# GATv2 layers and a mixture-of-experts block: the softmax denominator as a column of ones in the gathered rows

## The chip, the core and the metric

The kernel runs on one core of a Trainium2 chip. The metric is the device time of one execution in microseconds; before the change the median of three runs is 3907.43 us (3906.66 to 3908.99). A profile is one execution, recorded by the hardware. Its engines are PE (matmuls) with PEld (its weight loads), DVE (vector), ACT (scalar), POOL (which sends the indirect transfers) and SP (which sends the other transfers). L879 is line 879 of the kernel.

## What is computed

A graph of 6250 nodes with 256 features and 100000 edges, sorted by target node, goes through two attention layers and then through a mixture of eight experts. What matters here is one attention layer:

```
xl, xr = x @ Wl, x @ Wr
xj = xl[src]                                   # a gathered row per edge
h = leaky_relu(xj + xr[dst] + eattr @ We, 0.2)
logits = h @ att
m = segment_max(logits, dst)
ex = exp(logits - m[dst])
denom = segment_sum(ex, dst)                   # the softmax denominator
out = segment_sum(xj * (ex / denom[dst])[:, None], dst) + b
```

Each node also has an edge to itself. After layer 1 come a batch norm and a PReLU, after layer 2 a batch norm, the residual and a PReLU; then a layer norm, the routing of each node to one expert with limited room, two matmuls per expert, and the sum with the input.

## The kernel before, in words

Nodes lie in 50 blocks of 125, one node per partition; `H` holds per partition and block the running sum of weighted rows, and later the features. Edges come in tiles of 256 (two halves of 128, `u`). A tile meets one block in a step; there are 440 steps in each of the two layers, in an order that the chip works out from the sorted targets. Each engine runs its own list of instructions, a loop with 8 steps in its body (`periods`): the first 8 steps are written out, then come 54 turns, then the last few. The registers with block and tile numbers are loaded anew at the start of every turn. Engines wait for one another by semaphores only. `k` is the turn's step, and each piece works on step `k` minus a lag of 0 to 5, so six steps are under way at once.

The pieces of a step, by line:

- L489/L490 SP: the tile's targets, sent to all partitions, and its edge attributes. L630 POOL: two gathers of 128 rows of `xl` from a table in HBM into `xj`, a ring of 8; it waits for L879 to free a slot.
- L1293 DVE: `ST`, which edge has which target. L913 PE: `xr` and edge weights for each edge. L1303 DVE: adds the gathered rows, into `zs`. Every row has 257 columns: 256 features and a linear part of the logit.
- L704 ACT: relu of `zs`. L1280 DVE: two dot products with the attention vector, which give the negative logits `nlog`.
- L889 PE: spreads `nlog` over the nodes; in layer 0 L893 PE also sums edge attributes. L746 ACT: `mpos`, a large number where an edge does not belong to a node. L1271 DVE: masks and takes the minimum with `old_min`, giving `new_min`. L1274 DVE, layer 0: sum of the attributes.
- L722 ACT: the exponential, whose accumulated sum is `den_t`. L724: `resc`, the factor for what was summed before. L726: `NM`, the new minimum of the block. L729: `DEN = DEN * resc + den_t`. L735: `old_min` of the next step, read from `NM`. L740, layer 0: copies a transposed tile.
- L901 PE: transposes the exponentials; L710 ACT copies them into `Es`. L879 PE: the aggregation, `Es` times `xj`, 256 columns into one PSUM bank. L1255 DVE: `H = H * resc +` that bank; the next L879 waits for it.

ACT's order in a step is L704, L710, L722, L724, L726, L729, L735, L740, L746. DVE's is L1255, L1271, L1274, L1280, L1293, L1280, L1303. PE's is L879, L889, L893, L901, L913, L920 (L893 and L920 in layer 0 only).

Ahead of each loop the features go through two matmuls (L858), whose results ACT copies into `XL` (L688) and SP writes to the table (L474). After it come the edges of each node to itself, which also scale `DEN` (L1353 to L1357), and the statistics of the batch norm over chunks of ten blocks of `H`. A row of the table also serves as the row of the token buffer of the experts, whose last column carries the node's number.

Of the kernel before, what the change touches and what calls it, by code (L numbers as in the profile page):

```python
# [22 lines left out]
ALU = mybir.AluOpType  # L23
# [39 lines left out]
def program(nc, x, src, dst, ea, layers, gate_w, gate_b, w1, b1, w2, b2, out):  # L63
# [7 lines left out]
    G = 2  # L71
# [31 lines left out]
    ea_rows = nc.dram_tensor("ea_rows", (2, ROWS * P), F32, kind="Internal").ap()  # L103
    xl_table = [nc.dram_tensor(f"xl_table{l}", (N, W), F32, kind="Internal").ap() for l in range(2)]
    tok_buf = nc.dram_tensor("tok_buf", (NX * CAP + N, W), F32, kind="Internal").ap()
    me_rows = nc.dram_tensor("me_rows", (2, N), F32, kind="Internal").ap()
    y_tok = nc.dram_tensor("y_tok", (N + len(MT) * P, D), F32, kind="Internal").ap()

    with ExitStack() as ctx:
        def sb(name, shape, dt=F32):  # L110
            return ctx.enter_context(nc.sbuf_tensor(name, shape, dt))
# [4 lines left out]

        H = sb("H", [P, NB, D])
        XR = sb("XR", [P, NB, W])
        XL = sb("XL", [P, NB, W])
        Hn, XRn, XLn = H[0:PB], XR[0:PB, :, 0:D], XL[0:PB, :, 0:D]  # L120
# [19 lines left out]

        Wlr = sb("Wlr", [P, 2, 2 * W])
        WeB = sb("WeB", [P, 2, W])
        att_relu = sb("att_relu", [P, D])
# [9 lines left out]
        XJ = 8  # L153
        xj = sb("xj", [P, XJ, G, W])
        dst_b = sb("dst_b", [P, 4, TE])
# [13 lines left out]
        resc = sb("resc", [P, 4])  # L169
        den_t = sb("den_t", [P, 4])  # L170
        NM = sb("NM", [P, NB])
# [59 lines left out]
        w2_sb = carve(XRf, 2 * FC * D).rearrange("p (s f d) -> p s f d", s=2, f=FC)  # L231
        tok = carve(XRf, len(MT) * W).rearrange("p (m d) -> p m d", m=len(MT))
        y_sb = carve(XRf, len(MT) * D).rearrange("p (m d) -> p m d", m=len(MT))
# [18 lines left out]
        tok_id = [carve(xjf, len(MT), I32) for _ in range(2)]  # L252
        step_src = xjf[:, 4 * G * W:4 * G * W + SG * G * P].rearrange("p (c u e) -> p c u e", c=SG, u=G)
        zf = zs[:, :, :, :].rearrange("p s g w -> p (s g w)")
# [15 lines left out]
        b2B = Wlr[:, :, :].rearrange("p c w -> p (c w)")  # L270
        zero_rows = mpos[:, 0:2, :].rearrange("p s e -> p (s e)")[:, 0:W]
        XR_zero = Srow[0:1, :, :, :].rearrange("p s g e -> p (s g e)")[:, 0:W].unsqueeze(1).to_broadcast([1, NB, W])
# [61 lines left out]
        s_sT, s_sT_out = sem("s_sT"), sem("s_sT_out")  # L334
        s_den = sem("s_den")
        s_old = sem("s_old")
# [74 lines left out]
        def _(sp):  # L411
# [38 lines left out]
            for l, (Wl, Wr, We, att_d, b_d, g_d, beta_d, a_d) in enumerate(layers):  # L450
# [61 lines left out]
            cleared = 0  # L512
            for buf, width, R in ((tok_buf, W, NX * CAP), (y_tok, D, N)):
# [59 lines left out]
        def _(pool):  # L573
# [27 lines left out]
            def staged_copy(feats, k, j):  # L601
                g.tensor_copy(staged[0:PB, j:j + 1, :], feats[0:PB, bass.ds(k, 1), 0:D]).then_inc(s_staged, 1)

# [7 lines left out]
            for l in range(2):  # L611
                base = l * STEPS
                for c in range(CH):
                    if l:
                        with pool.Fori(0, CB // 2) as turn:
                            pool.wait_ge(s_feat, turn + (c * (CB // 2) + 1))
                            for j in range(2):
                                slot_free(turn * 2 + (c * CB + j), s_tp, NB)
                                staged_copy(H, turn * 2 + (c * CB + j), j)
                    pool.wait_ge(s_staged, l * NB + (c + 1) * CB)  # L620

                    g.memset(chunk(Hn, c), 0.0).then_inc(s_cleared, 1)
# [37 lines left out]
        def _(act):  # L660
# [7 lines left out]
            for l in range(2):  # L668
                base = l * STEPS
                if l == 0:  # L670
                    act.wait_ge(s_edges_out, 16 * 6)
                    act.wait_ge(s_src_out, 32)
                    act.wait_ge(s_stairs, 1)

                for k, j in blocks_by_chunk(act, l):
# [8 lines left out]
                    if live(k, 1, NB):  # L684
                        s = (j - 1) % 2
                        act.wait_ge(s_lin, l * NB + k)
                        act.sem_inc(s_tick)
                        a.activation(XL[0:PB, bass.ds(k - 1, 1), :], ps[0:PB, 2 * s:2 * s + 1, 0:W], ACT.Copy).then_inc(s_xl, 1)  # L688

# [4 lines left out]
                for k, j in periods(act, STEPS, UN, LAG):  # L694
# [16 lines left out]
                    if live(k, 3, STEPS):  # L711
# [5 lines left out]
                        if reused(k, 3, 4) or l:  # L717
                            act.wait_ge(s_acc, base + k - 6)
                        if reused(k, 3, 1):
                            act.wait_ge(s_den, base + k - 3)  # L720
                        act.sem_inc(s_tick)
                        a.activation(ETs[0:PB, s, :], mk[0:PB, s, :], ACT.Exp, bias=new_min[0:PB, q:q + 1], scale=-1.0,  # L722
                                     accum_out=den_t[0:PB, q:q + 1]).then_inc(s_num, 1)
                        a.activation(resc[0:PB, q:q + 1], old_min[0:PB, q:q + 1], ACT.Exp, bias=new_min[0:PB, q:q + 1],  # L724
                                     scale=-1.0).then_inc(s_et, 1)
                        a.activation(NM[0:PB, bass.ds(b_, 1)], new_min[0:PB, q:q + 1], ACT.Copy).then_inc(s_nm, 1)  # L726
                        act.wait_ge(s_et, base + k - 2)
                        act.sem_inc(s_tick)
                        a.activation(DEN[0:PB, bass.ds(b_, 1)], DEN[0:PB, bass.ds(b_, 1)], ACT.Identity, bias=den_t[0:PB, q:q + 1],  # L729
                                     scale=resc[0:PB, q:q + 1]).then_inc(s_den, 1)  # L730
                    if live(k, 3, STEPS) and live(k, 2, STEPS):
# [75 lines left out]
        def _(pe):  # L807
# [33 lines left out]
            for l in range(2):  # L841
# [30 lines left out]
                for k, j in periods(pe, STEPS, UN, LAG):  # L872
                    if live(k, 4, STEPS):
# [4 lines left out]
                        for u in range(G):  # L878
                            mm = t.matmul(ps[0:PB, 6, 0:D], Es[:, s, u, :], xj[:, r, u, 0:D], start=u == 0, stop=u == G - 1)  # L879
                        mm.then_inc(s_agg, 1)  # L880
# [142 lines left out]
        def _(dve):  # L1023
# [162 lines left out]
            for l in range(2):  # L1186
# [38 lines left out]
                v.memset(old_min[:, 0:1], START)  # L1225
                v.memset(DEN[:, :], 0.0)
                if l == 0:
# [8 lines left out]
                for k, j in periods(dve, STEPS, UN, LAG):  # L1236
# [10 lines left out]
                    if live(k, 5, STEPS):  # L1247
# [4 lines left out]
                        if reused(k, 5, 1):  # L1252
                            dve.wait_ge(s_acc, base + k - 5)
                        dve.sem_inc(s_tick)
                        v.scalar_tensor_tensor(H[0:PB, bass.ds(b_, 1), :].rearrange("p o d -> p (o d)"), H[0:PB, bass.ds(b_, 1), :].rearrange("p o d -> p (o d)"),  # L1255
                                               resc[0:PB, r:r + 1], ps[0:PB, 6, 0:D], ALU.mult, ALU.add).then_inc(s_acc, 1)
                    if live(k, 3, STEPS):
# [38 lines left out]
                    if live(k, 1, STEPS):  # L1296
# [303 lines left out]
```

## Time and profile before

| | |
|---|---|
| median of three runs | 3907.43 us |
| the profiled execution | 3910.88 us, span 3908.7 us |
| PE busy | 3428.4 us, 88% |
| DVE busy | 2963.4 us, 76% |
| ACT busy | 2630.5 us, 67% |
| POOL busy | 1918.1 us, 49% |

```profile
## 2 busy tenths in 40 slices
PE   3899999999999999786999999999999734499994
DVE  4488888888888888875999999999999878221112
ACT  1388888888888888524888888888888523111210
PEclk9999999999999999898999999999999965699997
```

Each digit is the busy share in one fortieth of the span, 97.7 us. The first loop of edge steps fills the slices 3 to 16, the second the slices 19 to 31; what lies between them is the end of layer 1 and the start of layer 2, and the last slices are the experts. A busy share doesn't say which engine sets the pace; that is read from who waits for whom.

### The profile page before, as it was taken

To read this page: it belongs to the slowest core of one execution; us is meant where nothing else is said; L and a number is where in the kernel's file an instruction comes from. 1 tells how busy PE (TensorE), PEld (TensorE's weight loads), DVE (VectorE), ACT (ScalarE), POOL (GpSimd) and SP (SyncE) were. 2 spreads that over 40 slices of the span, in tenths; PEclk is the share of its full clock that TensorE was granted. 3 is DMA by queue.
4 is the path that set the end of the run, shared out by engine and by line. 5 is a ranking of instruction groups with operands and counts; after the bars stand their busy time and mean duration, and the time that the engine had idled before them with its cause. 6 is when DMAs were issued, how large, how long until landed. Compare 5 with 4: busy or idle time off the path is not lost.

```text
span 3908.7 us, 96982 instructions
## 1 busy us (share of the span) xinstructions
PE 3428.4 (88%) x18582; PEld 2724.0 (70%) x18583; DVE 2963.4 (76%) x9953; ACT 2630.5 (67%) x9033; POOL 1918.1 (49%) x1958
## 2 busy tenths in 40 slices
PE   3899999999999999786999999999999734499994
PEld 3688888888888888475777777777777424366662
DVE  4488888888888888875999999999999878221112
ACT  1388888888888888524888888888888523111210
POOL 1166666666666664024777677776777023311110
PEclk9999999999999999898999999999999965699997
DMA  5255555555555554005555555555655091321215
GB/s 135 73 132 128 128 128 127 127 127 128 127 127 128 127 127 106 11 1 137 146 143 143 142 143 143 142 144 142 143 144 142 12 207 44 90 75 61 81 54 142
DMA packets 306982, 449.91 MB, mean 115 GB/s; under 512 B 53204, under 2 KB 244869, under 8 KB 306922
## 3 DMA queue, kind: packets, MB, share of 16 engines
q0 software_dynamic: 94336, 246.64, 25.9%
q1 hardware_dynamic: 212586, 202.64, 21.4%
q14 instruction: 44, 0.36, 0.0%
q8 instruction: 16, 0.26, 0.0%
HBM read 399.01 MB, written 49.76 MB: 115 GB/s over the span
## 4 chain that ended last, share of the span: by engine, by line
PE 19%; ACT 13%; issue 9%; DVE 6%; ACTq 2%; DVEq 1%; SPq 1%; DMA 1%; POOL 1%; POOLq 0%
PE ps L1009 6%; PE ps L999 5%; ACT ETs L722 4%; PE ps L879 3%; ACT Es L710 3%; ACT zs L704 2%; PE ps L913 2%; PE ps L889 2%; ACT resc L724 1%; ACT old_min L735 1%; ACT mpos L746 1%; ACTq L698 1%; DVE zs L1280 1%; POOL tok_buf L644 1%; DVE H L1464 1%
## 5 line engine op out<-in xcount | busy, mean ns | idle before, releaser
L630 POOL DMA_INDIRECT xj<-xl_table,src_step x1760 | 1697.2, 964 | 919.5 <-PE ps L879 557.0
L879 PE MATMUL ps<-xj,Es 128*125 128x256 f32 x3520 | 936.9, 388 | 62.7 <-ACT Es L710 61.0
L913 PE MATMUL ps<-XR,ST 128*128 x3520 | 926.5, 386 | 52.0 <-DVE ST L1293 33.2
L1280 DVE CUSTOM_DVE_ANT_0 zs<-zs,att_relu 128x256 f32<-128x256 f32 x1760 | 844.9, 480 | 11.5 <-ACT zs L704 9.6
L879 PEld LDWEIGHTS ps<-xj,Es 128*125 128x125 f32 x3520 | 599.2, 187 | 213.2 <-DVE H L1255 64.9
L913 PEld LDWEIGHTS ps<-XR,ST 128*128 128x128 f32 x3520 | 602.5, 191 | 121.8 <-issue 71.1
L1303 DVE TENSOR_TENSOR zs<-xj,ps 128x514 f32<-128x514 f32 x880 | 602.9, 685 | 11.4 <-PE ps L913 4.1
L704 ACT ACTIVATE zs<-zs 128x512 f32<-128x512 f32 x880 | 545.5, 620 | 88.7 <-issue 80.2
L889 PEld LDWEIGHTS ps<-ident,nlog 128*125 128x125 f32 x3520 | 457.5, 186 | 194.5 <-DVE nlog L1280 146.9
L889 PE MATMUL ps<-ident,nlog 128*125 128x128 f32 x3520 | 575.6, 286 | 6.8 <-DVE nlog L1280 6.1
L1271 DVE CUSTOM_DVE_ANT_0 mk<-mpos,ps,old_min 125x256 f32<-125x256 f32 x880 | 422.9, 481 | 148.9 <-PE ps L893 124.6
L722 ACT ACTIVATE ETs<-mk,new_min 125x256 f32<-125x256 f32 x880 | 447.0, 508 | 129.1 <-DVE new_min L1271 108.5
L1255 DVE SCALAR_TENSOR_TENSOR H<-H,resc,ps 125x256 f32 x880 | 421.0, 478 | 89.5 <-issue 64.1
L729 ACT ACTIVATE DEN<-DEN,den_t,resc x880 | 340.1, 386 | 77.2
L746 ACT ACTIVATE mpos<-ST 125x256 f32<-125x256 f32 x880 | 353.8, 402 | 34.7 <-DVE ST L1293 34.7
L802 ACT ACTIVATE XL<-ps,b1T 128x489 f32<-128x489 f32 (+1 forms) x128 | 85.5, 668 | 389.4 <-PE ps L999 389.4
L901 PE MATMUL ps<-ident,ETs 125*128 125x125 f32 x1760 | 347.5, 279 | 0.0
L1293 DVE TENSOR_SCALAR ST<-dst_b,node_id 125x256 f32<-125x256 f32 x880 | 317.6, 361 | 30.4 <-DMA ST<-ea_rows 30.1
L710 ACT ACTIVATE Es<-ps 128x250 f32<-128x250 f32 x880 | 319.6, 363 | 4.5 <-PE ps L901 2.1
L655 POOL DMA_INDIRECT y_tok<-XR,xj x64 | 61.8, 966 | 411.4 <-DVE XR L1516 377.3
L724 ACT ACTIVATE resc<-old_min,new_min 125x1 f32<-125x1 f32 x880 | 245.2, 279 | 0.0
L901 PEld LDWEIGHTS ps<-ident,ETs 125*128 125x128 f32 x1760 | 236.0, 162 | 0.3 <-ACT ETs L722 0.2
(241 smaller groups left out, 4347.2 us busy)
## 6 DMA issues: line engine op xcount, KB each, us to landing
dst_b<-dst_rows SPq DMA_DIRECT2D x880, 128.0 KB
xj<-xl_table,src_step POOLq DMA_INDIRECT x1760
XR<-in_L_ffn_w SPq DMA_DIRECT2D x16, 1024.0 KB, 7.7
ST<-ea_rows SPq DMA_DIRECT2D x880, 2.0 KB
xl_table<-XL SPq DMA_DIRECT2D x10, 1124.4 KB
tok_buf<-mpos SPq DMA_DIRECT2D x1, 7838.5 KB
XR<-tok_buf SPq DMA_DIRECT2D x8, 899.5 KB
y_tok<-mpos SPq DMA_DIRECT2D x1, 6144.0 KB
```

The lines of the kernel that those rows point to most:

```text
L630: g.indirect_dma_start(xj[:, s, u, :], None, xl_table[l], bass.IndirectOffsetOnAxis(src_step[:, u, k:k + 1], 0)).then_inc(s_xj[s], 16)
L704: a.activation(zs[:, s, :, 0:D], zs[:, s, :, 0:D], ACT.Relu).then_inc(s_relu, 1)
L710: a.activation(Es[:, s, :, :], ps[:, 5, 0:G * PB].rearrange("p (g n) -> p g n", g=G), ACT.Copy).then_inc(s_e, 1)
L722: a.activation(ETs[0:PB, s, :], mk[0:PB, s, :], ACT.Exp, bias=new_min[0:PB, q:q + 1], scale=-1.0, accum_out=den_t[0:PB, q:q + 1]).then_inc ...
L879: mm = t.matmul(ps[0:PB, 6, 0:D], Es[:, s, u, :], xj[:, r, u, 0:D], start=u == 0, stop=u == G - 1)
L889: mm = t.matmul(ps[0:PB, 4, u * P:(u + 1) * P], nlog[:, r, u:u + 1].to_broadcast([P, PB]), ident[:, :], start=True, stop=True)
L901: mm = t.transpose(ps[:, 5, u * PB:(u + 1) * PB], ETs[0:PB, s, u * P:(u + 1) * P], ident[0:PB, 0:PB])
L913: mm = t.matmul(ps[:, 2 * s + u, 0:W], ST[:, r, u * P:(u + 1) * P], XR[:, bass.ds(blocks[j], 1), :].rearrange("p o w -> p (o w)"), start=T ...
L1255: v.scalar_tensor_tensor(H[0:PB, bass.ds(b_, 1), :].rearrange("p o d -> p (o d)"), H[0:PB, bass.ds(b_, 1), :].rearrange("p o d -> p (o d)" ...
L1271: v.tensor_tensor_reduce(mk[0:PB, s, :], mpos[0:PB, r, :], ps[0:PB, 4, 0:TE], 1.0, old_min[0:PB, r:r + 1], ALU.add, ALU.min, new_min[0:PB, ...
L1280: return v.tensor_tensor_reduce(zs[:, s, u, 0:D], zs[:, s, u, 0:D], att_relu[:, :], 1.0, zs[:, s, u, D:W], ALU.mult, ALU.add, nlog[:, r, u ...
L1303: v.tensor_tensor(zs[:, s, :, :], xj[:, r, :, :], ps[:, 2 * s:2 * s + 2, 0:W], ALU.add).then_inc(s_zs, 1)
```

## The change

The rows become 258 columns wide (`WT`): the last column is one for every node. It is written once into `XL`, goes into the table, and comes with each gathered row. The aggregation (L879) then sums the exponentials themselves in its last column, and the update of `H` (L1255), now of `HD` with 258 columns per block, rescales and adds that column with the others. The exponential no longer gives an accumulated sum, and L729 is gone; `DEN` is copied out of `HD` after the loop. `WeB`, the edge weights, has no tile of its own any more but lies in the last slot of `xj`, so POOL waits for the rows made from it before the gathers. The core of the diff (`H` is now a view of `HD`; DVE's other reads of `xj` and `XL` name 257 of the 258 columns):

```diff
+    WT = D + 2
-    xl_table = [nc.dram_tensor(f"xl_table{l}", (N, W), F32, kind="Internal").ap() for l in range(2)]
-    tok_buf = nc.dram_tensor("tok_buf", (NX * CAP + N, W), F32, kind="Internal").ap()
+    xl_table = [nc.dram_tensor(f"xl_table{l}", (N, WT), F32, kind="Internal").ap() for l in range(2)]
+    tok_buf = nc.dram_tensor("tok_buf", (NX * CAP + N, WT), F32, kind="Internal").ap()
-        H = sb("H", [P, NB, D])
+        HD = sb("HD", [P, NB, WT])
+        H = HD[:, :, 0:D]
-        XL = sb("XL", [P, NB, W])
+        XL = sb("XL", [P, NB, WT])
-        WeB = sb("WeB", [P, 2, W])
-        xj = sb("xj", [P, XJ, G, W])
+        xj = sb("xj", [P, XJ, G, WT])
+        WeB = xj[:, XJ - 1, :, 0:W]
-        den_t = sb("den_t", [P, 4])
...
+                sp.wait_ge(s_one, 1)
                 xl_v = xl_table[l].rearrange("(b p) w -> p b w", p=PB)
...
-                    g.memset(chunk(Hn, c), 0.0).then_inc(s_cleared, 1)
+                    g.memset(chunk(HD[0:PB], c), 0.0).then_inc(s_cleared, 1)
                 pool.wait_ge(s_step_idx, 1)
                 pool.wait_ge(s_table, 32 * CH * (l + 1))
+                pool.wait_ge(s_we, 16 + 32 * (l + 1))
...
                     act.wait_ge(s_stairs, 1)
+                    act.wait_ge(s_consts, 1)
+                    a.activation(XL[0:PB, :, W:WT], ones[0:PB, 0:NB].unsqueeze(2), ACT.Copy).then_inc(s_one, 1)
...
-                        if reused(k, 3, 1):
-                            act.wait_ge(s_den, base + k - 3)
                         act.sem_inc(s_tick)
-                        a.activation(ETs[0:PB, s, :], mk[0:PB, s, :], ACT.Exp, bias=new_min[0:PB, q:q + 1], scale=-1.0,
-                                     accum_out=den_t[0:PB, q:q + 1]).then_inc(s_num, 1)
+                        a.activation(ETs[0:PB, s, :], mk[0:PB, s, :], ACT.Exp, bias=new_min[0:PB, q:q + 1], scale=-1.0).then_inc(s_num, 1)
...
-                        act.wait_ge(s_et, base + k - 2)
-                        act.sem_inc(s_tick)
-                        a.activation(DEN[0:PB, bass.ds(b_, 1)], DEN[0:PB, bass.ds(b_, 1)], ACT.Identity, bias=den_t[0:PB, q:q + 1],
-                                     scale=resc[0:PB, q:q + 1]).then_inc(s_den, 1)
...
-                            mm = t.matmul(ps[0:PB, 6, 0:D], Es[:, s, u, :], xj[:, r, u, 0:D], start=u == 0, stop=u == G - 1)
+                            mm = t.matmul(ps[0:PB, 6, 0:WT], Es[:, s, u, :], xj[:, r, u, :], start=u == 0, stop=u == G - 1)
...
-                v.memset(DEN[:, :], 0.0)
...
-                        v.scalar_tensor_tensor(H[0:PB, bass.ds(b_, 1), :].rearrange("p o d -> p (o d)"), H[0:PB, bass.ds(b_, 1), :].rearrange("p o d -> p (o d)"),
-                                               resc[0:PB, r:r + 1], ps[0:PB, 6, 0:D], ALU.mult, ALU.add).then_inc(s_acc, 1)
+                        v.scalar_tensor_tensor(HD[0:PB, bass.ds(b_, 1), :].rearrange("p o d -> p (o d)"), HD[0:PB, bass.ds(b_, 1), :].rearrange("p o d -> p (o d)"),
+                                               resc[0:PB, r:r + 1], ps[0:PB, 6, 0:WT], ALU.mult, ALU.add).then_inc(s_acc, 1)
...
-                        v.tensor_tensor(zs[:, s, :, :], xj[:, r, :, :], ps[:, 2 * s:2 * s + 2, 0:W], ALU.add).then_inc(s_zs, 1)
+                        v.tensor_tensor(zs[:, s, :, :], xj[:, r, :, 0:W], ps[:, 2 * s:2 * s + 2, 0:W], ALU.add).then_inc(s_zs, 1)
...
-                dve.wait_ge(s_den, base + STEPS)
+                v.tensor_copy(DEN[0:PB, :], HD[0:PB, :, W])
```

## Rows read from the trace of the kernel before

**Rows 1.** The page, busy us (share of the span) and instructions of each engine.

```profile
PE 3428.4 (88%) x18582; PEld 2724.0 (70%) x18583; DVE 2963.4 (76%) x9953; ACT 2630.5 (67%) x9033; POOL 1918.1 (49%) x1958
```

**Rows 2.** Line 1271 alone in 300:1500 and 2000:3000: ns min/median/max, first and last start.

```profile
L1271 DVE CUSTOM_DVE_ANT_0 mk<-mpos,ps,old_min x386: 479/481/483, 300.0 to 1498.9; 125x256 f32<-125x256 f32 x193
...
L1271 DVE CUSTOM_DVE_ANT_0 mk<-mpos,ps,old_min x360: 479/481/484, 2000.6 to 2997.6; 125x256 f32<-125x256 f32 x180
```

**Rows 3.** Timeline, steady step of layer 1, DVE and PE: start, length, [idle before, releaser].

```profile
2411.07 0.48 DVE L1271 CUSTOM_DVE_ANT_0 mk<-mpos,ps,old_min 125x256 f32<-125x256 f32 x1
...
2412.68 0.51 PEld L889 LDWEIGHTS ps<-ident,nlog 128*125 128x125 f32 x4 [0.28 <-DVE nlog L1280]
2412.69 0.70 PE L889 MATMUL ps<-ident,nlog 128*125 128x128 f32 x4
...
2413.15 0.47 DVE L1255 SCALAR_TENSOR_TENSOR H<-H,resc,ps 125x256 f32 x1
...
2413.67 0.48 DVE L1271 CUSTOM_DVE_ANT_0 mk<-mpos,ps,old_min 125x256 f32<-125x256 f32 x1
```

**Rows 4.** Timeline, the same step on ACT.

```profile
2411.70 0.51 ACT L722 ACTIVATE ETs<-mk,new_min 125x256 f32<-125x256 f32 x1
2412.11 0.19 ACT L722 ACTIVATION_READ_ACCUMULATOR ETs<-mk,new_min 125x1 f32 x1
2412.20 0.28 ACT L724 ACTIVATE resc<-old_min,new_min 125x1 f32<-125x1 f32 x1
2412.39 0.19 ACT L726 ACTIVATE NM<-new_min 125x1 f32 x1
2412.66 0.39 ACT L729 ACTIVATE DEN<-DEN,den_t,resc  x1
2412.96 0.18 ACT L735 ACTIVATE old_min<-NM 125x1 f32 x1
```

**Rows 5.** Timeline, a turn of the loop in layer 1.

```profile
2415.27 0.39 ACT L729 ACTIVATE DEN<-DEN,den_t,resc  x1
...
2416.43 0.48 DVE L1255 SCALAR_TENSOR_TENSOR H<-H,resc,ps 125x256 f32 x1 [0.56 <-issue]
2416.88 0.63 ACT L704 ACTIVATE zs<-zs 128x512 f32<-128x512 f32 x1 [0.82 <-issue]
2416.90 0.48 DVE L1271 CUSTOM_DVE_ANT_0 mk<-mpos,ps,old_min 125x256 f32<-125x256 f32 x1
...
2417.54 0.54 DVE L1280 CUSTOM_DVE_ANT_0 zs<-zs,att_relu 128x256 f32<-128x256 f32 x1 [0.15 <-ACT zs L704]
...
2417.91 1.12 PE L879 MATMUL ps<-xj,Es 128*125 128x256 f32 x4 [0.80 <-ACT Es L710]
```

**Rows 6.** Timeline of layer 0, a steady step's minimum, then a turn.

```profile
804.27 0.48 DVE L1271 CUSTOM_DVE_ANT_0 mk<-mpos,ps,old_min 125x256 f32<-125x256 f32 x1 [0.31 <-PE ps L893]
...
805.87 0.39 ACT L729 ACTIVATE DEN<-DEN,den_t,resc  x1
...
806.25 0.36 ACT L740 ACTIVATE Srow<-ps 128x256 f32<-128x256 f32 x1
...
807.59 0.64 ACT L704 ACTIVATE zs<-zs 128x512 f32<-128x512 f32 x1 [0.67 <-issue]
...
808.62 1.12 PE L879 MATMUL ps<-xj,Es 128*125 128x256 f32 x4 [0.27 <-ACT Es L710]
```

**Rows 7.** The view of waits over the span: us in total, times, longest.

```profile
ACT zs L704 <- issue: 80.2, 108, 0.8
```

**Rows 8.** Groups by line over the span: busy us, mean ns | idle before, releasers.

```profile
L630 POOL DMA_INDIRECT xj<-xl_table,src_step x1760 | 1697.2, 964 | 919.5 <-PE ps L879 557.0 <-issue 350.9 <-DMA xl_table<-XL 11.6
...
L1303 DVE TENSOR_TENSOR zs<-xj,ps 128x514 f32<-128x514 f32 x880 | 602.9, 685 | 11.4 <-PE ps L913 4.1 <-DMA xj<-xl_table,src_step 3.7 <-issue 1.0
...
L1335 DVE TENSOR_TENSOR xj<-XL,ps 125x257 f32<-125x257 f32 x100 | 41.9, 419 | 11.1 <-PE ps L933 10.3 <-issue 0.7
...
L1371 DVE TENSOR_TENSOR H<-H,zs 125x2560 f32<-125x2560 f32 x10 | 27.5, 2819 | 0.1
```

More of the change, by code:

```diff
@@ L231, in program @@
         w2_sb = carve(XRf, 2 * FC * D).rearrange("p (s f d) -> p s f d", s=2, f=FC)
-        tok = carve(XRf, len(MT) * W).rearrange("p (m d) -> p m d", m=len(MT))
+        tok = carve(XRf, len(MT) * WT).rearrange("p (m d) -> p m d", m=len(MT))
         y_sb = carve(XRf, len(MT) * D).rearrange("p (m d) -> p m d", m=len(MT))
@@ L252, in program @@
         tok_id = [carve(xjf, len(MT), I32) for _ in range(2)]
-        step_src = xjf[:, 4 * G * W:4 * G * W + SG * G * P].rearrange("p (c u e) -> p c u e", c=SG, u=G)
+        step_src = xjf[:, 4 * G * WT:4 * G * WT + SG * G * P].rearrange("p (c u e) -> p c u e", c=SG, u=G)
         zf = zs[:, :, :, :].rearrange("p s g w -> p (s g w)")
@@ L270, in program @@
         b2B = Wlr[:, :, :].rearrange("p c w -> p (c w)")
-        zero_rows = mpos[:, 0:2, :].rearrange("p s e -> p (s e)")[:, 0:W]
+        zero_rows = mpos[:, 0:2, :].rearrange("p s e -> p (s e)")[:, 0:WT]
         XR_zero = Srow[0:1, :, :, :].rearrange("p s g e -> p (s g e)")[:, 0:W].unsqueeze(1).to_broadcast([1, NB, W])
@@ L325, in program @@
         s_table = sem("s_table")
+        s_one = sem("s_one")
         s_state = sem("s_state")
@@ L334, in program @@
         s_sT, s_sT_out = sem("s_sT"), sem("s_sT_out")
-        s_den = sem("s_den")
         s_old = sem("s_old")
@@ L512, in _ @@
             cleared = 0
-            for buf, width, R in ((tok_buf, W, NX * CAP), (y_tok, D, N)):
+            for buf, width, R in ((tok_buf, WT, NX * CAP), (y_tok, D, N)):
                 RP = R // P * P
@@ L601, in staged_copy @@
             def staged_copy(feats, k, j):
-                g.tensor_copy(staged[0:PB, j:j + 1, :], feats[0:PB, bass.ds(k, 1), 0:D]).then_inc(s_staged, 1)
+                g.tensor_copy(staged[0:PB, j:j + 1, :], feats[0:PB, bass.ds(k, 1), :]).then_inc(s_staged, 1)
             pool.wait_ge(s_src_out, 32)
@@ L687, in _ @@
                         act.sem_inc(s_tick)
-                        a.activation(XL[0:PB, bass.ds(k - 1, 1), :], ps[0:PB, 2 * s:2 * s + 1, 0:W], ACT.Copy).then_inc(s_xl, 1)
+                        a.activation(XL[0:PB, bass.ds(k - 1, 1), 0:W], ps[0:PB, 2 * s:2 * s + 1, 0:W], ACT.Copy).then_inc(s_xl, 1)
                 act.wait_ge(s_stairs, 1)
@@ L1326, in _ @@
                     v.memset(zero_rows[:, 0:D], 0.0)
-                    v.memset(zero_rows[:, D:W], float(N)).then_inc(s_zero_src, 1)
+                    v.memset(zero_rows[:, D:WT], float(N)).then_inc(s_zero_src, 1)
                 for k, j in periods(dve, NB, SL, 2):
@@ L1334, in _ @@
                         dve.sem_inc(s_tick)
-                        v.tensor_tensor(xj[0:PB, j, 0:1, :], XL[0:PB, bass.ds(k, 1), :], ps[0:PB, j:j + 1, 0:W], ALU.add).then_inc(s_self_z, 1)
+                        v.tensor_tensor(xj[0:PB, j, 0:1, 0:W], XL[0:PB, bass.ds(k, 1), 0:W], ps[0:PB, j:j + 1, 0:W], ALU.add).then_inc(s_self_z, 1)
                     if live(k, 2, NB):
```

## The prediction

> **What bounds the kernel now.** I read the page's busy shares first [rows 1]: PE 88%, DVE 76%, ACT 67% of a span of 3908.7 us (3910.88 us as timed, 3.4 us above the median of the runs, 3907.43). The shares don't say what a step of the edge loop waits for, so I went to the loop itself, which the change touches. The view of line 1271, one instruction per step, gives the pace [rows 2]: in layer 0, 386 of them start from 300.0 to 1498.9 us, 1198.9/385 = 3.114 us a step; in layer 1, 360 from 2000.6 to 2997.6, 997.0/359 = 2.777 us a step. The two loops of 440 steps are thus some 2590 us, two thirds of the time.
>
> Then the timeline of one steady step of layer 1 [rows 3]. Line 1271 (the minimum) starts at 2411.07 and again at 2413.67: 2.60 us. Between them DVE finishes nlog, for which PE's line 889 had waited 0.28; line 889 spreads it (2412.69, 0.70 long, until 2413.39), and 0.28 later the next minimum starts. DVE's accumulation (line 1255) was over at 2413.62, 0.05 before. So the steady circle is nlog, line 889, minimum: DVE and PE, no ACT. ACT is busy for nearly all of the step, but off that circle. In layer 0 the row of the minimum names its releaser, line 893 on PE, after 0.31 us idle [rows 6]: the same circle with one more matmul. **A steady step does not get shorter from less ACT work.**
>
> The mean step is longer than the steady one: 8 x 2.777 = 22.22 against 8 x 2.60 = 20.8 us in layer 1, so about 1.4 us is lost at each turn of the loop, which holds 8 steps. There, ACT stands out [rows 5]: its relu (line 704) starts at 2416.88 after 0.82 us idle put down to "issue", DVE's line 1280 then waits 0.15 for it, and PE's line 879 waits 0.80 for ACT's copy into Es that follows. In layer 0 the same pause is 0.67, and PE waits 0.27 for ACT [rows 6]. Over the span it is 80.2 us in 108 waits [rows 7], 54 turns in each layer. **ACT is late only at the turns, and only there can the edit pay.**
>
> **The change part by part.** *ACT loses work.* In a steady step [rows 4] the exponential starts at 2411.70, its accumulator read at 2412.11, resc at 2412.20, NM at 2412.39, DEN at 2412.66, old_min at 2412.96. Without the accumulator read, resc can start at 2412.11: 0.09 saved. DEN goes, but old_min now waits for NM itself. The nearest row is DEN, which waited for resc in the same way: resc ended at 2412.48 and DEN started 0.18 later. NM, 0.09 earlier, ends at 2412.30 + 0.19 = 2412.49, so old_min starts at about 2412.67 in place of 2412.96. On the engine ACT gains 0.29 us per step.
>
> ScalarE's price, from the Trainium skill, "ScalarE: Activation LUTs", section What ACT_TABLE_LOAD costs: about 280 ns plus 0.833 per element with a pointer bias, and 93 ns of overlap, so an estimate of 0.40 us from the exponential to the next start. The trace has 0.41 [rows 4]; by the page the engine's gain would be 0.30, which moves the sum by nothing that counts.
>
> How much of that reaches the relu of a turn? From DEN's start to that relu are 2416.88 - 2415.27 = 1.61 us in layer 1 [rows 5] and 807.59 - 805.87 = 1.72 in layer 0 [rows 6]. Layer 0 has one more instruction in that stretch, line 740, which is 0.36 long, yet the stretch is only 0.11 longer. So the pause is not counted from the engine's last instruction but from the reading of the instructions ahead of it, and an instruction less there is worth about what it takes to read. DEN has, besides itself, a wait and a semaphore step and addresses from registers, so more than line 740's 0.11; the engine's 0.29 is the upper end. Below nothing is excluded: nothing is added to ACT's stream in the loop. I take 0.20, halfway between the two rows.
>
> The Trainium skill, "Advanced Engine Details and Errata", section Sequencer Loop, says that other engine instructions are read and queued while control instructions run; the pair of stretches above agrees. Taken alone, it would leave the turn only the 0.11 of one instruction read: that is rival B.
>
> *Layer 1, a turn.* With the relu 0.20 earlier, line 1280 gains at least the 0.15 that its row shows as waiting. Es and line 879 come 0.20 earlier, out of 0.80, and line 889, the next on PE, with them. PE was the later of the two, so I let 0.20 go through to the next minimum: 54 x 0.20 = 10.8 us; if DVE's 0.15 decides, 8.1.
>
> *Layer 0, a turn.* PE's line 879 waits 0.27 for Es [rows 6]; its four matmuls, 1.12 long, hold line 889 back, and line 893 and the minimum behind that. The 0.20 fits into the wait, but DVE names no wait on ACT there, so its own chain must be close behind; I take 0.19, with 0.10 as the low end: 54 x 0.19 = 10.3 us. The sum of gains is 21.1 us.
>
> *PE: 258 columns instead of 256 (line 879).* 2/256 of the row's 1.12 us is 0.009 us a step. In a steady step it is hidden, since PE waits 0.28 for nlog [rows 3]. At a turn line 879 stands on the path about twice: 108 x 2 x 0.009 = 1.9 us. Without cover it would be 880 x 0.009 = 7.9 us.
>
> *DVE: 258 elements (line 1255).* From the rows of 257 and 514 elements [rows 8], (685 - 419)/257 = 1.035 ns per element: 2.1 ns, under the 0.05 us before the minimum in a steady step; twice per turn, 0.5 us. Uncovered, 1.8 us.
>
> *Rows of 258 in H, XL and xj.* Operands that lay in one run are now cut into runs with a gap. From 514 elements (two runs) to 2560 (ten runs) it is (2819 - 685)/2046 = 1.043 ns per element, against 1.035: at most 2 ns for a run [rows 8]. I count zero; the bound is 0.02 us for each of some 30 whole-chunk operations, 0.6 us.
>
> *Gathers and table.* A table row grows from 1028 to 1032 bytes, 0.4%. The gathers' POOL queue mostly waits for line 879 to free a slot (557.0 us) and for the table 11.6 us in all [rows 8]; 0.4% of that is 0.05 us. POOL's new wait for the edge weights' rows stands behind the wait for the table, with the gathers queued behind it; those rows are sent before the table is. Zero; if they were late, each microsecond would show once per layer.
>
> *Outside the loop.* One ACT instruction fills the column of ones ahead of the first copies; two copies read DEN out after the loops, between the last accumulation and what follows. Each lies between 0 and 0.42 us (the 257-element row, [rows 8]); I take 0.6 us for the three. SP's new wait is over long before its first table transfer. The memset of DEN that goes lay beside a wait.
>
> Sum against the profiled execution: 3910.88 - 21.1 + 1.9 + 0.5 + 0.6 = 3892.8 us. Less 3.4, the distance to the median: **3889 us**, 0.5% faster.
>
> **The rivals.**
> A, the forecast: 0.15 to 0.25 us gained per turn, 3883 to 3896. Chance 0.50.
>
> B: the turn is set by reading instructions, and DEN was cheap to read; old_min's new wait takes its place. Gains of 0 to 0.11 per turn are 0 to 12 us, less 3: 3898 to 3910. For it: "issue" as the releaser of the pause, and the 0.11 above. Against: DEN carries more than line 740. At the bottom of this case lies the one in which the change doesn't do what it says for the time, since DVE has its own pause at the turn (0.56, [rows 5]). Against that: rows 5 name ACT as last for both PE and DVE. Chance 0.28.
>
> C: ACT gains its whole 0.29 or more, because fewer address registers also shorten the pause itself. At 0.29 to 0.40 on ACT, of which DVE's own chain lets 0.26 to 0.35 through (my estimate, a tenth off): 108 x 0.26 to 0.35 = 28 to 38 less 3: 3872 to 3882. Chance 0.13.
>
> D, slower: the add of line 1303 now reads xj in two runs instead of one, and pays a second start for it. From 685 ns to at most 2 x 419 = 838: +0.15 us. In layer 1 only 0.05 of that is covered, so 440 x 0.10 = 44 us, less the gains of A: about 3933 at the worst. It begins to cost past 0.735 us and outweighs A past 0.78 (18 us / 440 = 0.04 more). Against it: its second operand is in two runs already, and ten runs cost nothing that shows [rows 8]. Chance 0.09, with the times from 3915 on.
>
> **How the numbers follow.** What a measurement here can tell from no change is 0.2%, 7.8 us: faster means below 3899.6. A and C are faster, and about a third of B: 0.50 + 0.13 + 0.08 = 0.71. Same: the rest of B, 0.20. Slower: D, 0.09. The range takes A, most of C and B: 3874 to 3909.
>
> **What would show it.** Right: line 729 and the accumulator read gone; exponential to resc about 0.41; the steady step of layer 1 unchanged at 2.60 us; the relu of a turn about 0.2 earlier against the minimum of the same turn; the mean step 0.02 to 0.03 us shorter in both layers, the rest of the stages as they were. Wrong in A's size, if ACT's "issue" pause per turn grows by what DEN left (B). Wrong in kind, if the steady step itself moves: shorter, and ACT was on the circle after all; longer, and line 1303 or line 879 came onto it (D).

## The result and the profile after

| | before | after |
|---|---|---|
| median, six runs each side by side | 3907.87 us | 3891.26 us (3889.46 to 3895.0) |
| ratio, 95% interval | | 0.9957 [0.9946, 0.9968] |
| profiled execution, span | 3908.7 us | 3889.1 us |

The forecast was 3889 us, in a range of 3874 to 3909. The change takes 16.6 us between the medians and 19.6 us between the two profiled executions, whose traces are compared here. Line numbers are now those of the changed kernel, and further down those of the kernel whose rows are shown. The page's first part answers [rows 1]:

```profile
PE 3430.9 (88%) x18582; PEld 2733.1 (70%) x18583; DVE 2955.2 (76%) x9953; ACT 2411.8 (62%) x7274; POOL 1917.7 (49%) x1958
```

ACT has lost 218.7 us of busy time and 1759 instructions, two in each of 880 steps, less the one that is added; the time fell by less than a tenth of that. The view of the minimum's line says where, in the stretches of [rows 2]: instructions, then first and last start.

```profile
L1268 DVE CUSTOM_DVE_ANT_0 mk<-mpos,ps,old_min x386: 479/481/484, 302.5 to 1496.7; 125x256 f32<-125x256 f32 x193
...
L1268 DVE CUSTOM_DVE_ANT_0 mk<-mpos,ps,old_min x363: 479/480/483, 2001.5 to 2998.1; 125x256 f32<-125x256 f32 x182
```

Layer 0 goes from 3.114 to 1194.2/385 = 3.102 us a step, layer 1 from 2.777 to 996.6/362 = 2.753. Over a whole loop, first minimum to last, layer 0 falls from 1367.8 to 1362.7 us (5.1) and layer 1 from 1220.5 to 1208.0 (12.5); the rest of the span gives 2.0. **Layer 1 gave what was forecast, layer 0 half of it.**

The steady step on ACT (timeline, layer 1; it answers [rows 4]):

```profile
2412.66 0.51 ACT L725 ACTIVATE ETs<-mk,new_min 125x256 f32<-125x256 f32 x1
2413.07 0.28 ACT L726 ACTIVATE resc<-old_min,new_min 125x1 f32<-125x1 f32 x1
2413.26 0.19 ACT L728 ACTIVATE NM<-new_min 125x1 f32 x1
2413.63 0.20 ACT L733 ACTIVATE old_min<-NM 125x1 f32 x1 [0.18 <-ACT NM L728]
```

From the exponential to old_min it is 0.97 us, where it was 1.26: the 0.29 of the forecast, and old_min waits 0.18 for NM, as DEN had for resc. The steady step is still 2.61 us (median of each layer 1 loop).

A turn of layer 1, all engines in order of time (it answers [rows 5]):

```profile
2402.12 0.20 ACT L733 ACTIVATE old_min<-NM 125x1 f32 x1 [0.18 <-ACT NM L728]
...
2403.26 0.48 DVE L1252 SCALAR_TENSOR_TENSOR HD<-HD,resc,ps 125x258 f32 x1 [0.57 <-issue]
2403.54 0.63 ACT L709 ACTIVATE zs<-zs 128x512 f32<-128x512 f32 x1 [0.85 <-DVE zs L1300]
2403.73 0.48 DVE L1268 CUSTOM_DVE_ANT_0 mk<-mpos,ps,old_min 125x256 f32<-125x256 f32 x1
...
2404.21 0.48 DVE L1277 CUSTOM_DVE_ANT_0 zs<-zs,att_relu 128x256 f32<-128x256 f32 x1
...
2404.57 1.13 PE L877 MATMUL ps<-xj,Es 128*125 128x258 f32 x4 [0.64 <-ACT Es L715]
...
2406.48 0.48 DVE L1268 CUSTOM_DVE_ANT_0 mk<-mpos,ps,old_min 125x256 f32<-125x256 f32 x1
```

The relu starts 0.19 ahead of the minimum (before: 0.02), DVE's dots start 0.48 behind it without a wait (before: 0.64), PE waits 0.64 for Es (before: 0.80), and the next minimum comes 2.75 us later. The label of the relu's pause has changed to line 1300, but that instruction had ended at 2402.69, 0.85 earlier: the pause is the same "issue" as before.

The added columns and rows (groups by line; they answer [rows 8]):

```profile
L1300 DVE TENSOR_TENSOR zs<-xj,ps 128x514 f32<-128x514 f32 x880 | 603.6, 686 | 10.8 <-DMA xj<-xl_table,src_step 7.4 <-issue 0.8
...
L1332 DVE TENSOR_TENSOR xj<-XL,ps 125x257 f32<-125x257 f32 x100 | 42.2, 422 | 10.8 <-PE ps L931 9.9 <-issue 0.7
```

686 ns where it was 685, and 422 for 419: rows with a gap cost next to nothing, and the slower rival D has no ground.

### The profile page after: what moved, and what is told of

Its sections match the earlier page's. It is cut to its first block, busy times and chain, and to the rows that moved or that the text cites. A ratio compares the mean times of both kernels' runs of the same rounds, so it can differ in the third digit from the quotient of the medians.

```text
span 3889.1 us, 93409 instructions
## 1 busy us (share of the span) xinstructions
PE 3430.9 (88%) x18582; PEld 2733.1 (70%) x18583; DVE 2955.2 (76%) x9953; ACT 2411.8 (62%) x7274; POOL 1917.7 (49%) x1958
## 4 chain that ended last, share of the span: by engine, by line
PE 75%; DVE 9%; issue 7%; ACT 3%; SPq 2%; DMA 1%; ACTq 1%; DVEq 1%; POOL 1%; POOLq 0%
PE ps L877 18%; PE ps L911 17%; PE ps L887 10%; PE ps L1007 6%; PE ps L997 5%; PE ps L899 5%; PE ps L891 4%; PE ps L856 4%; PE ps L831 3%; PE ps L918 2%; DVE zs L1277 1%; ACTq L703 1%; ACT ETs L725 1%; SPq L429 1%; DVE HD L1252 1%
## 5 line engine op out<-in xcount | busy, mean ns | idle before, releaser
L877 PE MATMUL ps<-xj,Es 128*125 128x258 f32 x3520 | 924.5, 385 | 43.3 <-ACT Es L715 37.1
L1300 DVE TENSOR_TENSOR zs<-xj,ps 128x514 f32<-128x514 f32 x880 | 603.6, 686 | 10.8 <-DMA xj<-xl_table,src_step 7.4
L1252 DVE SCALAR_TENSOR_TENSOR HD<-HD,resc,ps 125x258 f32 x880 | 423.5, 481 | 93.2 <-issue 63.8
L744 ACT ACTIVATE mpos<-ST 125x256 f32<-125x256 f32 x880 | 362.5, 412 | 32.7 <-DVE ST L1290 32.7
L733 ACT ACTIVATE old_min<-NM 125x1 f32 x878 | 178.1, 203 | 160.7 <-ACT NM L728 160.7
```

What stands on the lines that cost most here:

```text
L744: a.activation(mpos[0:PB, s, :], ST[0:PB, s, :], ACT.Copy, bias=BIG, scale=-BIG).then_inc(s_mpos, 1)
L877: mm = t.matmul(ps[0:PB, 6, 0:WT], Es[:, s, u, :], xj[:, r, u, :], start=u == 0, stop=u == G - 1)
L1252: v.scalar_tensor_tensor(HD[0:PB, bass.ds(b_, 1), :].rearrange("p o d -> p (o d)"), HD[0:PB, bass.ds(b_, 1), :].rearrange("p o d -> p (o d)"),
L1300: v.tensor_tensor(zs[:, s, :, :], xj[:, r, :, 0:W], ps[:, 2 * s:2 * s + 2, 0:W], ALU.add).then_inc(s_zs, 1)
```

## Experiments

**Tables.** The start of every minimum is in the trace, so each of the eight steps of a loop turn has a median length, over 52 turns. In the kernels before and after only three of them differ from the steady step: the one that ends with the first minimum of the turn (*first*), and the two behind it (*second*, *third*). "relu" is from the exponential ahead of a turn to the relu behind it, median. "loop" is from first minimum to last; two executions of one kernel (a_all and a_all_again) differ there by 0.5 us in layer 0 and 0.7 in layer 1. All in us. Kernels named a_ are the changed kernel with one edit, those named b_ the kernel before.

| kernel | layer 1: relu | second | loop | layer 0: relu | second | loop |
|---|---|---|---|---|---|---|
| before | 2.58 | 2.95 | 1220.5 | 2.69 | 3.27 | 1367.8 |
| a_den | 2.49 | 2.84 | 1213.0 | 2.59 | 3.17 | 1363.0 |
| a_acc | 2.49 | 2.85 | 1213.5 | 2.62 | 3.19 | 1364.1 |
| after | 2.39 | 2.75 | 1208.0 | 2.51 | 3.16 | 1362.7 |
| a_narrow | 2.39 | 2.75 | 1207.8 | 2.51 | 3.16 | 1361.9 |
| a_actlate | 1.74 | 2.68 | 1203.6 | 1.86 | 3.16 | 1362.4 |
| b_actlate | 1.92 | 2.68 | 1210.3 | 2.03 | 3.16 | 1362.1 |

| kernel | layer 1: first, second, third | loop | layer 0: first, second, third | loop |
|---|---|---|---|---|
| before | 3.23, 2.95, 2.99 | 1220.5 | 3.41, 3.27, 3.20 | 1367.8 |
| after | 3.21, 2.75, 3.00 | 1208.0 | 3.41, 3.16, 3.20 | 1362.7 |
| a_peearly | 3.21, 2.75, 2.61 | 1186.4 | 3.41, 3.16, 3.08 | 1389.3 |
| a_dvelate | 2.55, 3.46, 2.72 | 1201.7 | 2.95, 3.41, 3.08 | 1343.9 |
| a_all | 2.55, 2.81, 2.60 | 1159.7 | 2.95, 3.06, 3.01 | 1321.6 |
| b_all | 2.56, 3.10, 2.60 | 1175.4 | 2.95, 3.05, 3.01 | 1321.5 |

Between before and after, the second step is the only one that moves by more than 0.02 us.

**a_narrow: the columns.**

```
-  t.matmul(ps[0:PB, 6, 0:WT], Es[...], xj[:, r, u, :], ...)
+  t.matmul(ps[0:PB, 6, 0:D], Es[...], xj[:, r, u, 0:D], ...)
   (and line 1252 over 256 columns)
```

> The changed kernel, but the aggregation (L877) and the accumulation (L1252) go over 256 columns again, so that the column of ones is gathered and stored but never summed: the edges' part of the denominator is left out. What the two columns cost is what this run is faster than the changed kernel (3891.3 us). The forecast priced them at 1.9 us on PE and 0.5 us on DVE: 3889. Theory 'turn' (the gain comes at the loop turns, through ACT's relu; the columns are small change): 3887 to 3891. Rival 'columns' (they lie uncovered on PE's side of the circle in each step, 4 matmuls of two columns more): up to 9.7 us faster, 3882.

Measured: 3891.66 us, ratio to before 0.9961 [0.9947, 0.9974]; 0.7 us above the expected range. The loops are 0.8 and 0.2 us shorter than after's, about as much as two executions of one kernel differ. So the columns cost about 1 us at most, where 2.4 were priced. "Columns" falls.

**a_den and a_acc: one of the two ACT instructions put back.**

```
+  a.activation(DEN[...], DEN[...], ACT.Identity, bias=resc[...], scale=resc[...]).then_inc(s_den, 1)   # a_den, with its two waits
+  ... ACT.Exp, ..., accum_out=den_t[0:PB, q:q + 1]).then_inc(s_num, 1)                                 # a_acc
```

> The changed kernel with the DEN activation put back on ACT after NM, with its wait for s_et and its count s_den that the next exponential waits for; it writes a DEN that is overwritten before use. Theory 'turn': ACT's step is 0.20 us longer again and the wait of old_min moves onto DEN; at the turns of layer 1 the relu starts 0.11 to 0.20 us later (6 to 11 us over 54 turns), in layer 0 0.05 to 0.10 (3 to 5 us), steady steps unchanged at 2.60 us: 3900 to 3907. Rival 'accumulator read' (the gain came from the read that the exponential no longer issues): within 2 us of 3891.3. Rival 'steady' (the steady steps pay too): some 0.2 us in each of 748 steps, over 3950.

> The changed kernel with the accumulated sum put back on the exponential (its result is read by nothing). Theory 'turn': 0.09 us of ACT per step, all of it at the turns at most: 0 to 5 us in layer 1, 0 to 4 in layer 0, so 3892 to 3900, likeliest 3895; with a_den the two add up to about what the change gained. Rival 'accumulator read' (it is the larger half): 3903 to 3908.

Measured: a_den 3895.36 us (0.9971 [0.996, 0.9983]), a_acc 3895.02 us (0.9974 [0.9962, 0.9985]). a_acc came where it was expected, a_den 5 us below its range; none of the rivals holds, since neither instruction is the larger half and the steady steps stay. In both layers each of the two puts the relu back by 0.08 to 0.11 us. In layer 1 the second step follows the relu: 2.75, then 2.84 or 2.85 with one of them, 2.95 with both. The loop follows too: 5.0 and 5.5 of 12.5 us. **In layer 0 they do not add up**: with one back the step is 3.17 or 3.19, with both 3.27. There the last tenth of the relu's advance buys nothing.

That the two weigh the same at the relu is a coincidence. The trace also records what ACT reads for itself between its instructions (waits, register addresses, branches, loads); the timeline leaves these records out. Here they are for the turns of layer 1, medians in us behind the exponential; "read" is the start of a wait's record:

| kernel | DEN's wait read | NM ends | old_min's wait for NM read | relu starts |
|---|---|---|---|---|
| after | | 0.79 | 0.82 | 2.39 |
| a_acc | | 0.88 | 0.91 | 2.49 |
| a_den | 0.72 | 0.79 | 0.90 | 2.49 |
| before | 0.82 | 0.88 | 0.99 | 2.58 |

From the reading of old_min's wait to the relu it is 1.57 to 1.59 us in all four. In layer 0 it is 1.69 to 1.71, while from the end of ACT's last instruction (`mpos`) to the relu it is 0.67 to 0.78 there: the relu's start is counted from the reading, as the prediction argued. The accumulator read costs the 0.09 by which NM ends later. With DEN, 0.17 to 0.18 pass from the reading of its wait to that of old_min's; but without DEN old_min waits for NM, which takes about half of that again, and 0.08 is left to gain.

**a_actlate and b_actlate: ACT no longer late at the turn.**

```
-  if j == 0: ... blocks = values_load(block_of[0:1, bass.ds(k, UN)], engines=ACT_ONLY)
+  if j == 2, ahead of the exponential's waits: ... bass.ds(k - 2, UN) ...
```

> The changed kernel with ACT's loading of its eight block numbers moved from the head of each loop turn to the third step of it, ahead of the wait of that step's exponential for the minimum, where ACT idles 0.2 to 0.3 us in the trace. Theory 'turn': the relu's pause of 0.85 us at the turn is in part this load; without it the relu starts 0.3 to 0.6 us earlier, layer 1 gains 15 to 30 us, layer 0 at most 5 since DVE's own pause and PE's issue lead there: 3860 to 3876. Rival 'branch' (the pause is the jump itself, not the load): 3888 to 3893. Rival 'load elsewhere' (ACT's load costs the same in the third step, since nothing covers it there): 3888 to 3895 with a step of some 3 us in the third place.

> The kernel before, with ACT's load of its block numbers moved from the head of a loop turn to the third step, as in a_actlate (3888.3 us). Theory 'turn': what the change took from ACT counts only where ACT is late, after the turn. With the load gone from there the kernel before is not late either: the step after the turn falls from 2.95 to 2.7 us in layer 1 and from 3.27 to 3.2 in layer 0, the time to 3886 to 3891, within 3 us of a_actlate, and the change is then worth nothing. Rival 'per step' (the ACT work removed has a worth of its own): it stays some 16 us above a_actlate, near 3904.

Measured: a_actlate 3888.29 us (0.9953 [0.994, 0.9967]), b_actlate 3893.63 us (0.9969 [0.9957, 0.9981]). The relu of a turn starts 0.66 us earlier against the exponential. So the pause is mostly the load of eight registers. The load has a record of its own, which the timeline leaves out and the view of its line shows (the changed kernel, ACT, PE and DVE; ns min/median/max):

```profile
L703 ACTq TENSOR_LOAD <-block_of x110: 537/547/2329, 176.2 to 2997.2; - x110
...
L903 PEldq TENSOR_LOAD <-block_of x110: 587/592/1991, 174.3 to 3000.3; - x110
...
L1237 DVEq TENSOR_LOAD <-block_of x110: 594/597/2201, 176.2 to 2996.5; - x110
```

It takes 0.55 us on ACT, 0.59 on PE and 0.60 on DVE. The Trainium skill, "DMA: Bandwidth & Descriptors", section Latency and other measured facts, has about 600 ns as the floor of a `tensor_load`; PE and DVE agree with that, ACT lies a little below it.

But a_actlate gained 3 us, not 15 to 30. Its time lies where both rivals put it, though neither is the cause: the relu did move, and the third step, where the load now stands, has the 3.00 us that it has in after, which fall to 2.61 when PE's load is moved (a_peearly). Of 0.66 only 0.07 reached the second step in layer 1, and nothing in layer 0. What is late next shows in the waits of PE in a_actlate's layer 0 loop (us in total, times, longest):

```profile
PE ps L887 <- DVE nlog L1277: 18.0, 54, 0.4
```

These are 54 waits, one per turn, on DVE's nlog. ACT's gain ends where the dots have no more to wait for. With that, before and after have the same second step, 2.68 and 3.16, and their layer 0 loops are 0.3 us apart: the change's gain at the turn has gone, as the theory wanted. The two kernels still differ by 5 us, more than the 3 that were expected: in layer 1 of b_actlate one more step, which ends with the minimum two steps behind ACT's load, takes 2.71 instead of 2.61, 54 x 0.10 = 5.4 us. There PE waits for ACT's copy again (waits of PE in b_actlate's layer 1 loop; a_actlate has 2 such waits, 1.0 us):

```profile
PE ps L879 <- ACT Es L706: 10.4, 53, 0.6
```

ACT's old work counts again where the load was put.

**a_peearly, a_dvelate, a_all: the other two loads.**

```
PE:   load moved from ahead of L911 to the head of the turn, ahead of the aggregation's wait
DVE:  at j == 0:  accumulate; minimum; dots(0); dots(1); load; ST; add   (was: load; accumulate; minimum; dots(0); ST; dots(1); add)
a_all: both, and ACT's load as in a_actlate
```

> The changed kernel, with PE's load of the eight block numbers moved from ahead of L911 to the head of the turn, ahead of the aggregation's wait for Es, which idles PE for 0.64 us there in layer 1. Theory: the pause of 0.29 us at L911 goes, and the second step after the turn falls from 3.00 to some 2.65 us in layer 1 and from 3.20 to some 3.05 in layer 0; 15 to 19 us and 5 to 9 us: 3863 to 3872. Since PE's own 'issue' took the place of the wait for Es in layer 0, the load may there push the aggregation later instead: then layer 0 gains nothing or loses 5 us, 3872 to 3880. Rival (the pause is the jump and stays where it is): 3889 to 3893.

> The changed kernel, with DVE's load of the block numbers moved from the head of the turn to behind the second dots of that step (which go ahead of the one-hot comparison in this step alone). Nothing of the chain minimum, dots, nlog to L887 lies behind the load then. Theory: the pause of 0.6 us ahead of the turn's accumulation shrinks by 0.3 to 0.4, and so does the step at the turn (3.21 in layer 1, 3.41 in layer 0); a part comes back in L1300 and the next relu. In layer 0, where nlog and not the aggregation set line 887 at the turn, 0.1 to 0.3 a turn go through: 5 to 16 us there, 0 to 16 in layer 1: 3860 to 3885. Rival (in layer 0 it is not DVE's chain that set the step after the turn): layer 0's loop keeps its 1362.7 us.

> The changed kernel with all three loads moved: ACT's to the third step, PE's to the head of the turn, DVE's behind the second dots. Theory: the three pauses lie in series (DVE's sets the step at the turn, ACT's the next, PE's the one after), so the gains add: 3 from ACT, 15 to 25 from PE, 5 to 25 from DVE, 3840 to 3868. Rival (one pause covers the other): no faster than the better of a_peearly and a_dvelate.

Measured: a_dvelate 3864.87 us (0.99 [0.9886, 0.9914]), inside its range, a_all 3802.43 us (0.9742 [0.9729, 0.9754]). a_peearly's executions fall into two groups, three at 3864.5 to 3867.0 us and four at 3893.5 to 3900.3, so its median says nothing; the first group lies where the gain was expected, the second above it. The profiled one is of the second group; there most steps of layer 0 that used to be steady, 219 of 269, alternate (timeline, DVE's minimum):

```profile
817.42 0.48 DVE L1268 CUSTOM_DVE_ANT_0 mk<-mpos,ps,old_min 125x256 f32<-125x256 f32 x1
...
820.59 0.48 DVE L1268 CUSTOM_DVE_ANT_0 mk<-mpos,ps,old_min 125x256 f32<-125x256 f32 x1 [0.50 <-PE ps L895]
...
823.67 0.48 DVE L1268 CUSTOM_DVE_ANT_0 mk<-mpos,ps,old_min 125x256 f32<-125x256 f32 x1 [0.37 <-PE ps L895]
...
826.89 0.48 DVE L1268 CUSTOM_DVE_ANT_0 mk<-mpos,ps,old_min 125x256 f32<-125x256 f32 x1 [0.38 <-issue]
...
829.97 0.48 DVE L1268 CUSTOM_DVE_ANT_0 mk<-mpos,ps,old_min 125x256 f32<-125x256 f32 x1 [0.37 <-PE ps L895]
```

They take 3.08 and 3.22 by turns, against 3.01, which makes layer 0's loop 26.6 us longer than after's. There is no trace of the first group, so whether its steps alternate too is not shown, and why an earlier load can start that is open. Layer 1 is clear: the third step falls from 3.00 to 2.61 and the loop by 21.6 us.

a_dvelate's loop is 18.8 us shorter in layer 0, so the rival, by which it keeps its length, falls. The gain lies in the first step (3.41 to 2.95) and the third; the second, where the order of DVE's work also changed, grows from 3.16 to 3.41. In layer 1 the first step gains 0.66 and the third 0.28, but the second loses 0.71 and the step ahead of the turn 0.12, and the loop gains 6.3 us: DVE now comes to its dots before ACT's late relu is there (waits of DVE in a_dvelate's layer 1 loop):

```profile
DVE zs L1273 <- ACT zs L709: 35.6, 56, 0.7
```

With all three moved the gains exceed those of the parts: 48.3 us in layer 1, where the three alone give 4.4, 21.6 and 6.3, and 41.1 in layer 0. The pauses were in part each other's cover; taking one away uncovers the next. The time came 38 us below the expected range.

**b_all: what the change is worth without the pauses.** The kernel before with the same three moves; a_all once more beside it.

> The kernel before with the three moved loads of a_all. Theory 'turn': the change is worth only what ACT is late by. With the loads away from the turn, in a_all the relu after the turn still waits for DVE (0.20 and 0.18 us on L1302), so ACT is late nowhere but at its own load in the third step; the old ACT work then costs 0 to 0.1 us a turn in each layer (b_actlate lost 0.10 there in layer 1): 3800 to 3813, likeliest 3808, against 3802 for a_all; the change is worth 0 to 10 us there. Rival 'per turn' (0.20 and 0.10 us per turn are lost wherever the loads stand): 3817 to 3820.

> The same kernel as a_all (3802.4 us), again beside b_all on its chip, so that the two stand in one comparison: 3798 to 3808.

Measured: b_all 3818.68 us (0.977 [0.9757, 0.9783]), a_all_again 3803.92 us (0.9733 [0.972, 0.9746]). I had expected 0 to 10 us between them; it is 14.8, and the rival's number was right. None of it is in layer 0 (1321.5 and 1322.1 us). In layer 1 it is the second step, 3.10 against 2.81; one more step is 0.1 longer than steady in either kernel (2.71 and 2.72). b_all's timeline there, ACT and DVE:

```profile
2346.32 0.63 ACT L700 ACTIVATE zs<-zs 128x512 f32<-128x512 f32 x1 [0.17 <-issue]
...
2346.34 0.48 DVE L1267 CUSTOM_DVE_ANT_0 mk<-mpos,ps,old_min 125x256 f32<-125x256 f32 x1
...
2346.98 0.48 DVE L1276 CUSTOM_DVE_ANT_0 zs<-zs,att_relu 128x256 f32<-128x256 f32 x1 [0.15 <-ACT zs L700]
...
2347.39 0.48 DVE L1276 CUSTOM_DVE_ANT_0 zs<-zs,att_relu 128x256 f32<-128x256 f32 x1
...
2348.14 0.35 DVE L1295 TENSOR_SCALAR ST<-dst_b,node_id 125x256 f32<-125x256 f32 x1 [0.25 <-issue]
...
2349.42 0.47 DVE L1267 CUSTOM_DVE_ANT_0 mk<-mpos,ps,old_min 125x256 f32<-125x256 f32 x1
```

and the same of a_all_again:

```profile
2317.54 0.63 ACT L705 ACTIVATE zs<-zs 128x512 f32<-128x512 f32 x1 [0.20 <-DVE zs L1302]
...
2317.73 0.48 DVE L1264 CUSTOM_DVE_ANT_0 mk<-mpos,ps,old_min 125x256 f32<-125x256 f32 x1
...
2318.21 0.48 DVE L1273 CUSTOM_DVE_ANT_0 zs<-zs,att_relu 128x256 f32<-128x256 f32 x1
...
2318.62 0.48 DVE L1273 CUSTOM_DVE_ANT_0 zs<-zs,att_relu 128x256 f32<-128x256 f32 x1
...
2319.24 0.39 DVE L1292 TENSOR_SCALAR ST<-dst_b,node_id 125x256 f32<-125x256 f32 x1
...
2320.54 0.47 DVE L1264 CUSTOM_DVE_ANT_0 mk<-mpos,ps,old_min 125x256 f32<-125x256 f32 x1
```

In the moved order both dots, the load and all of DVE's work behind them stand in one row behind the relu. In b_all that relu is late and the dots wait 0.15 for it; in a_all_again they start 0.48 behind the minimum, without a wait, 0.16 sooner. The other 0.13 lies between the second dots and the one-hot (0.75 against 0.62), where DVE's load is; what makes that longer in b_all is not settled. In the median of the turns the two parts are 0.18 and 0.10. So the old ACT work costs 0.29 in the second step here and 0.20 in the order of before; the larger part hangs on the relu, the rest is open.

## Why the prediction came out as it did

*What bounds the steady step* (nlog, line 889, minimum; no ACT): held. The steady steps are 2.61 and 3.01 us in before and after.

*Where the change pays* (the turns alone): held. The mean step is 0.024 us shorter in layer 1, as said, but only 0.012 in layer 0. The second step of a turn carries 54 x 0.20 = 10.8 of layer 1's 12.5 us and 54 x 0.11 = 5.9 against layer 0's 5.1; b_actlate, with ACT early there, has the second step of a_actlate.

*ACT's engine gain, 0.29*: held, to 0.01 us.

*0.20 of it at the relu*: the size held (0.19 in layer 1, 0.17 to 0.18 in layer 0), the working behind it did not, and that the two agree is luck. That the reading sets the pause was right. But I counted one instruction removed, DEN, and priced it halfway between two rows. DEN's reading was indeed worth 0.17 to 0.18, yet old_min's new wait for NM takes half of that back and leaves 0.08 (a_den). The accumulator read, which I had priced on the engine alone, adds its 0.09 at the relu (a_acc) and makes up for it.

*Layer 1, 10.8 us*: the loop gave 12.5. The gain went through PE and DVE alike: in the turn shown, dots 0.16 sooner, line 877 0.17 sooner against the minimum.

*Layer 0, 10.3 us*: **this is the term that was mis-sized.** It measured 5.1 us, a tenth of a microsecond per turn, which is the low end that stood beside it. I took PE's wait of 0.27 for Es [rows 6] as room for the whole 0.19. The wait did go; PE's waits in the loop of layer 0, in the kernel before:

```profile
PE ps L879 <- ACT Es L710: 15.0, 54, 0.6
```

and in the kernel after, where the 54 are gone:

```profile
PE ps L877 <- ACT Es L715: 0.5, 1, 0.5
```

But line 889 behind it waits for two things. In the turn of before these rows, which I had not read, stand behind [rows 6] (DVE and PE's weight loads):

```profile
807.69 0.48 DVE L1271 CUSTOM_DVE_ANT_0 mk<-mpos,ps,old_min 125x256 f32<-125x256 f32 x1
...
808.26 0.48 DVE L1280 CUSTOM_DVE_ANT_0 zs<-zs,att_relu 128x256 f32<-128x256 f32 x1
...
809.34 0.08 DVE L1280 DVE_READ_ACCUMULATOR2_ANT nlog<- 128x1 f32 x1
...
809.63 0.51 PEld L889 LDWEIGHTS ps<-ident,nlog 128*125 128x125 f32 x4 [0.29 <-issue]
```

and in after:

```profile
805.20 0.48 DVE L1268 CUSTOM_DVE_ANT_0 mk<-mpos,ps,old_min 125x256 f32<-125x256 f32 x1
...
805.68 0.48 DVE L1277 CUSTOM_DVE_ANT_0 zs<-zs,att_relu 128x256 f32<-128x256 f32 x1
...
805.97 1.13 PE L877 MATMUL ps<-xj,Es 128*125 128x258 f32 x4
...
806.75 0.09 DVE L1277 DVE_READ_ACCUMULATOR2_ANT nlog<- 128x1 f32 x1
...
807.04 0.51 PEld L887 LDWEIGHTS ps<-ident,nlog 128*125 128x125 f32 x4 [0.36 <-issue]
```

The weights of line 889 follow nlog's end at 0.20 to 0.21 us in both. The aggregation came 0.16 sooner against the minimum (0.77 for 0.93), nlog only 0.09 to 0.10 sooner: the dots started 0.57 behind the minimum and cannot start before 0.48, where DVE is free. So 0.09 was all there was to win in layer 0, and the 0.57 could be read before. a_actlate shows it: ACT another 0.66 earlier, and layer 0's second step stays at 3.16.

*Columns, elements, rows, gathers*: columns and elements at about 1 us at most for 2.4; rows of 258 at nothing. *Outside the loops*: +0.6 forecast, 2.0 less measured, in three stretches of 0.4 to 0.9. That is no finding: a_all and a_all_again, one kernel, differ by 6.3 us outside the loops.

The parts from the traces are 12.5 + 5.1 + 2.0 = 19.6 us, where the sum had 10.8 + 10.3 - 3.0 = 18.1. That the total came out near is in part luck: layer 0's term was twice too large, and layer 1, the columns and the stretches outside the loops made up for it. A's upper end, 3896, is a slip: 0.15 per turn gives some 3894. Of the rivals, B had DEN right (at most 0.11, with old_min's wait in its place) and left out the accumulator read; C falls, since 0.19 and not 0.29 reached the relu; D falls by the 686 ns.

## What to carry to other kernels

Work taken off an engine pays only in the steps where that engine is late, and there only until the next chain is last; before pricing a wait that will vanish, read how much sooner every other input of the waiting instruction can come. In this loop the load of registers at its head takes 0.55 to 0.60 us of each of three engines at every turn; moving each load to where its engine waits or nothing hangs on it paid most with all of them at once, because one pause hid another (a_all: 3802 us, 2.6% under the kernel before, where the change alone is 0.4% under it).

## What the hardware showed that was not expected

- At a loop turn ACT's relu starts a fixed time behind the reading of the last wait for ACT's own results (1.57 to 1.59 us in layer 1, 1.69 to 1.71 in layer 0, in the four kernels with the load at the head of the turn), whatever lies on the engine. So DEN, 0.39 us long, is worth 0.08 to 0.10 us there (a_den), as much as an accumulator read of 0.19 that only makes that wait end later (a_acc).
- The load of eight block numbers holds ACT's next relu up by 0.66 us (2.39 to 1.74 behind the exponential). The timeline shows it as "issue", or under the name of an engine that had long been done; the view of its line shows the load itself, 0.55 us.
- One program can come out at two times: a_peearly's two groups of executions are some 30 us apart, and the one traced, of the slower group, has steps of layer 0 at 3.08 and 3.22 us by turns.
